# Weighings from turn 18, later output products for three groups, and key biases ahead of the second layer norm

### What is the reference?

```python
x = x + L0_xattn(layernorm(x), ctx)        # linear in x, plus the mean of ctx
x = x + L0_ffn(layernorm(x))               # 8 experts, one of them per token
# third step, H = 16 heads of DK = 64:
Q = layernorm(x) @ Wq.T + bq
K = ctx @ Wk.T + bk
V = ctx @ Wv.T + bv
attn = softmax(Q @ K.T / sqrt(DK))         # per head, over 6404 keys
x = x + concat_heads(attn @ V) @ Wo.T
x = x + L1_ffn(layernorm(x))               # a shared expert and 8 routed ones
```

### What was edited?

The weighing lags become 18, 19, 20 for groups 0, 1, 2 and 21 for the rest; the number of turns stays. For groups 0 to 2 the output product and its addition to x come 4 turns after the last weighing in place of 3. The key biases of heads 2 to 15 (`make_key_bias(1)`, 14 instructions of TensorE), which stood behind the scores of turn 0, go ahead of the turning of the second layer norm, and 12 warming products stand there in place of 36; VectorE's copy of these biases moves ahead of turn 0.

```diff
-WEIGH_LAGS = [STEPS + 6, STEPS + 7, STEPS + 8]
+WEIGH_LAGS = [STEPS + 5, STEPS + 6, STEPS + 7, STEPS + 8]

 OUTPUT_AT = {"invert": 0, "scale": 0, "turn": 2, "take": 2, "output": 3, "add": 3}
+EARLY_OUTPUT_AT = {"invert": 0, "scale": 0, "turn": 2, "take": 2, "output": 4, "add": 4}

 def groups_out(t, what):
-    at = lambda g: (LAST_BUT_ONE_AT if g == GROUPS - 2 else OUTPUT_AT)[what]
+    at = lambda g: (EARLY_OUTPUT_AT if g < len(WEIGH_LAGS) - 1 else LAST_BUT_ONE_AT if g == GROUPS - 2 else OUTPUT_AT)[what]
     return [g for g in range(GROUPS - 1) if (g + 1) * STEPS + weigh_lag(g) + at(g) == t]

@@ on_tensor
         make_key_bias(0)
-        keep_warm(nc, pv_ps, ones16, 36)
+        make_key_bias(1)
+        keep_warm(nc, pv_ps, ones16, 12)
         ln2.tensor(pe)
@@ on_tensor, in the loop over turns
                     scores(t, i)
-                if t == 0:
-                    make_key_bias(1)
                 if t in QUERY_AT:
@@ on_vector
         take_low(0)
+        take_key_bias(1)
 
         for t in range(TURNS):
@@ on_vector, in the loop over turns
                     maximum(t, i)
-                if t == 0:
-                    take_key_bias(1)
                 if t in QUERY_AT:
```

### What does the profiler show before the change?

How to read it: one execution, slowest core, us unless ns; L and a number is a source line. 1 busy time by engine, 2 the same in 40 slices (tenths; PEclk the granted TensorE clock), 3 DMA queues, 4 the chain that set the end, 5 groups by cost and what they waited for, 6 DMA issues and landing times.

```text
span 368.8 us, 10598 instructions; the slowest of 8 cores (366.6 to 368.8 us)
## 1 busy us (share of the span) xinstructions
PE 351.4 (95%) x4541; PEld 329.6 (89%) x4541; DVE 299.0 (81%) x415; ACT 260.0 (70%) x353; POOL 242.7 (66%) x160
## 2 busy tenths in 40 slices
PE   3979999989999999999999999999999999998997
PEld 2869899879998899889999999999999999898897
DVE  4722379979999899899988989898989889994643
ACT  3646669788777778777777778777777785894321
POOL 3627399038776867897777778667775776989500
PEclk9989999999999999999999999999999999999999
DMA  7999800700000000000000000000000004910000
GB/s 195 324 286 339 296 4 0 258 3 0 4 0 3 2 2 2 2 2 3 2 2 2 2 3 2 2 3 2 2 2 2 2 2 137 324 59 2 2 2 9
DMA packets 5296, 21.04 MB, mean 57 GB/s; under 512 B 873, under 2 KB 1282, under 8 KB 4866
## 3 DMA queue, kind: packets, MB, share of 16 engines
q1 hardware_dynamic: 5250, 20.37, 17.1%
HBM read 20.30 MB, written 0.07 MB: 55 GB/s over the span
## 4 chain that ended last, share of the span: by engine, by line
PE 80%; DVE 5%; ACT 4%; DMA 4%; POOL 2%; issue 2%; SPq 1%; DVEq 0%; ACTq 0%
PE psum L739 11%; PE psum L765 11%; PE psum L743 11%; PE psum L740 11%; PE psum L767 11%; PE psum L766 11%; DMA score_ring<-in_wk 4%; POOL score_ring L955 2%; PE psum L1206 2%; PE psum L511 2%; ACT score_ring L857 1%; DVE running_max L1012 1%; PE psum L133 1%; DVE score_ring L1054 1%; PE psum L498 1%
## 5 line engine op out<-in xcount | busy, mean ns | idle before, releaser
L955 POOL TENSOR_TENSOR score_ring<-score_ring 128x1024 f16<-128x1024 f32 (+1 forms) x100 | 186.0, 1864 | 77.6 <-ACT score_ring L867 77.3
L765 PE MATMUL psum<-ctx_h,score_ring 128*128 128x129 f16 x816 | 143.1, 221 | 0.4 <-POOL score_ring L955 0.3
L767 PE MATMUL psum<-ctx_h,score_ring 128*128 128x129 f16 x816 | 143.2, 220 | 0.0
L766 PE MATMUL psum<-ctx_l,score_ring 128*128 128x128 f16 x816 | 143.1, 218 | 0.0
L1054 DVE TENSOR_TENSOR score_ring<-score_ring,psum 128x1024 f32<-128x1024 f32 (+1 forms) x104 | 123.1, 1191 | 0.5 <-PE psum L781 0.5
L857 ACT ACTIVATE score_ring<-psum 128x1024 f32<-128x1024 f32 (+1 forms) x91 | 91.6, 1007 | 42.7 <-issue 27.3
L867 ACT ACTIVATE score_ring<-score_ring 128x1024 f32<-128x1024 f32 (+1 forms) x104 | 107.3, 1037 | 15.3 <-DVE score_ring L1054 14.2
L739 PE MATMUL psum<-region 128*128 128x256 f16 x408 | 111.3, 273 | 1.6 <-DVE running_max L1012 1.2
L743 PE MATMUL psum<-region 128*128 128x256 f16 x408 | 111.2, 273 | 0.2 <-DVE region L982 0.2
L740 PE MATMUL psum<-region 128*128 128x256 f16 x408 | 111.2, 273 | 0.0
L1012 DVE TENSOR_TENSOR running_max<-psum,running_max 128x1024 f32<-128x1024 f32 x77 | 94.1, 1223 | 19.7 <-ACT score_ring L857 16.4
(11 more groups left out here) (170 smaller groups left out, 366.2 us busy)
## 6 DMA issues: line engine op xcount, KB each, us to landing
ctx_raw<-in_up SPq DMA_DIRECT2D x1, 2304.0 KB, 10.6
region<-in_gate SPq DMA_DIRECT2D x1, 2304.0 KB, 11.0
region<-in_down SPq DMA_DIRECT2D x1, 2304.0 KB, 16.6
score_ring<-in_ctxT SPq DMA_DIRECT2D x5, 448.0 KB, 5.7
score_ring<-in_up SPq DMA_DIRECT2D x4, 512.0 KB, 16.2
score_ring<-in_down SPq DMA_DIRECT2D x4, 512.0 KB, 17.6
ctx_raw<-in_ctx_tiles SPq DMA_DIRECT2D x5, 384.0 KB, 17.3
ctx_raw<-in_ctx_tiles SPq DMA_DIRECT2D x3, 448.0 KB, 17.1
```

The source lines that it names most:

```text
L765: nc.tensor.matmul(out, high(t)[:, p], ops.ctx_h[:, tile, 0:AUG], start=begin, stop=False, skip_group_check=True)
L766: nc.tensor.matmul(out[:, 0:D], high(t)[:, p], ops.ctx_l[:, tile, :], start=False, stop=False, skip_group_check=True)
L767: last = nc.tensor.matmul(out, low(t)[:, p], ops.ctx_h[:, tile, 0:AUG], start=False, stop=end, skip_group_check=True)
L955: nc.gpsimd.tensor_tensor(low(t)[:, 0:w], slot(t)[:, 0:w], high(t)[:, 0:w], ALU.subtract).then_inc(rest_done, 1)
```

### How long did it take before?

| | before |
|---|---|
| median of 3 runs | 369.89 us (369.87 to 370.14) |
| the profiled execution, its own time | 370.63 us |
| span of its slowest core in the trace | 368.8 us (all cores: 366.6 to 368.8) |
| granted TensorE clock | 0.995 on that core, 1.000 on the others |
| busy share: TensorE, VectorE, ScalarE, GpSimd | 95%, 81%, 70%, 66% |
| chain that ended last, share of TensorE | 80% |

### What was expected?

TensorE, 95% busy, was taken to bound the kernel from turn 0 to the end of the weighings. The terms 1.3 + 0.25 + 0.8 - 0.15 gave 2.2 us less: 367.7 us, range 366.9 to 368.8.

### What happened to the run time?

New time over old: 0.9945, so faster.

| | before | after |
|---|---|---|
| median, 20 runs each | 370.15 us | 368.5 us |
| ratio, 95% interval | | 0.9945 (0.9929 to 0.9962) |
| profiled execution, slowest core's span | 368.8 us | 365.7 us |
| VectorE: second layer norm written to its last instruction (core 0) | 323.66 us | 321.19 us |

The account below looks back on a forecast made before the run.

Parts of the forecast that it names:

- Key biases: Ahead of the layer norm's turning: 14 instructions replace 24 warming products, turning some 0.15 us later, about 1.3 us gained.
- The strongest doubt: VectorE keeps its old pace in turns 3 to 12, early weighing delays maxima 0.5, third gap costs 1.0: about 370.6 us.
- Outputs: Output products of groups 0 and 1 wait 0.4 us each for ScalarE's copy; a turn more removes both: 0.8 us.
- First weighing: A weighing of about 1.36 us fits behind turn 18's scores, the next waits 0.7; about 0.25 us stays as gain.
- Third gap: Third turn without a weighing, ahead of group 3: TensorE runs ahead of VectorE, costing 0.15 us; two lost 0.2 in all.

### Why was the prediction right, and where its terms were off?

The forecast was 367.7 us, 2.2 less, from four terms. The median is 368.5 us; the measured ratio, 0.9945, is about 2.0 us less (1.4 to 2.6), and the trace shows 2.47 less from the second layer norm to the end. The main cause: TensorE, which is 95% busy and sets the time, is rid of two kinds of delay, the key biases between the scores of turns 0 and 1 and the waits of two output products. With the key biases of heads 2 to 15 moved into the place of warming products and the output products of groups 0 and 1 a turn later, and nothing else changed, the kernel took 367.01 us against 369.84, and 321.04 us in place of 323.66 from the layer norm to the end. That is the whole gain; the earlier start of the weighings, for which four lags came in place of three, takes 0.15 of it back.

The stretches in the table are between VectorE's copies that open a group's maxima (turns 13, 26, 39 and so on), the first from the end of the layer norm, on a core granted a clock of 1.00.

| term | forecast | shown | by |
|---|---|---|---|
| key biases in the place of 24 warming products | 1.3 | 1.28 | 27.36 to 26.08 us up to turn 13 |
| output products of groups 0 and 1 a turn later | 0.8 | 1.34 | alone: 206.54 to 205.20 us from turn 13 to 91 |
| first weighing a turn earlier | 0.25 | 0.18 | 13 to 26: 1.18 longer with 1.36 more work |
| third turn without a weighing | -0.15 | -0.34 | 52 to 65: 1.02 shorter with 1.36 less work |

**Key biases.** The step was that 1.48 us go from between the scores of turns 0 and 1, and that the biases cost only some 0.15 where warming products stood. It held, with 0.23 in place of the 0.15: the turning of the layer norm came 0.31 us after the rows were written (42.77 against 42.46) where it had come 0.08 after them (43.22 against 43.14). TensorE's turning and VectorE's writing of the rows, before and then after:

```profile
43.22 0.32 PE L172 MATMUL psum<-ident,scaled 128*128 128x128 f32 x1
42.80 0.34 DVE L154 TENSOR_SCALAR scaled<-x,ln_mv,ln_rstd 128x128 f32<-128x128 f32 x1
```

```profile
42.77 0.28 PE L175 MATMUL psum<-ident,scaled 128*128 128x128 f32 x1
42.12 0.34 DVE L157 TENSOR_SCALAR scaled<-x,ln_mv,ln_rstd 128x128 f32<-128x128 f32 x1
```

With the biases moved and all 36 warming products kept, the gain was gone: 27.42 us up to turn 13 (27.36 before). Nor would fewer warming products alone have given it, since the turning stood only 0.08 behind the rows. So it is an exchange of filler for work. With 12 warming products the clock granted to TensorE stayed at 1.00 from there on. The prediction took the warming products' 2.17 us over 36 as 0.06 each; 24 of them were worth 1.34, 0.056 each. The 2.17 include the modelled end of the last one, and the starts say it better: 36 between 41.21 and 43.22. The Trainium skill, page "TensorE: Matmul & The Clock Gate", section "Wait — 56ns, not 53.3ns?", has 55.6 ns from start to start for 128 columns at 2.4 GHz. The trace agrees: 2.01 us over 36 is 55.8 ns, at a granted clock of 1.00.

**The strongest doubt.** VectorE, nearly without a pause in turns 3 to 12, might have kept its pace. It did not need to catch up: it had stood idle for 1.13 us ahead of turn 1's maxima, and after the change it went from turn 0's maxima to turn 1's at once (46.79 and 1.35 long, then 48.10). With the key biases alone moved, the stretch from turn 13 to turn 91 stayed at 206.53 us (206.54 before), so nothing was taken back later either.

**Outputs, the term that was off most.** The step was that a turn more takes away two waits of an output product for ScalarE's copy, and that a wait costs the idle time that the row of waits names, 0.4 us twice. The first half held, the size did not. With the output products of groups 0 and 1 alone put a turn later, the stretches with them (26 to 39 and 39 to 52) became 0.67 and 0.63 shorter, and turns 13 to 91 1.34. Here are TensorE and its weight loads before, around group 0's output product, and the same after:

```profile
124.31 0.27 PE L743 MATMUL psum<-region 128*128 128x256 f16 x1
124.99 0.71 PE L793 MATMUL psum<-value_out,weighted 128*128 128x128 f32 x4 [0.41 <-ACT weighted L889]
125.54 0.22 PE L765 MATMUL psum<-ctx_h,score_ring 128*128 128x129 f16 x1
```

```profile
124.20 0.10 PEld L743 LDWEIGHTS psum<-region 128*128 128x128 f16 x1
124.99 0.52 PEld L793 LDWEIGHTS psum<-value_out,weighted 128*128 128x128 f32 x4 [0.69 <-ACT weighted L889]
```

```profile
123.53 0.27 PE L746 MATMUL psum<-region 128*128 128x256 f16 x1
123.64 0.61 PE L796 MATMUL psum<-value_out,weighted 128*128 128x128 f32 x4
124.09 0.22 PE L768 MATMUL psum<-ctx_h,score_ring 128*128 128x129 f16 x1
```

```profile
123.53 0.53 PEld L796 LDWEIGHTS psum<-value_out,weighted 128*128 128x128 f32 x4
```

Two things are not in the 0.41. First, a scores product is shown as 0.27 us busy, while in a stream the next one starts 0.11 after it (123.53 to 123.64); idle time is counted only from the 0.27 on, so 0.16 more is lost, 0.57 in all (124.31 to 124.99, less 0.11). Second, without a wait the loads of the output product's weights start at 123.53, 0.11 ahead of the product, under the last scores; with the wait, loads and product start together at 124.99, because what ScalarE copies (`weighted`) is itself the weight. The product then holds TensorE for 0.55 (124.99 to 125.54) and not 0.45 (123.64 to 124.09). 0.57 and 0.10 make the 0.67. The Trainium skill, page "TensorE: Matmul & The Clock Gate", section "Step-by-step: what each phase is for", says that TensorE pulls weight loads ahead of products that still run; the trace agrees, with 0.11 us after and none before, where the load had to wait itself.

**First weighing.** The step was that it fits behind turn 18's scores, that the next one waits 0.7 for its low half, and that 0.25 of its 1.36 us stays. The waits came as 0.21 and 0.66, both on GpSimd's low halves, and 0.18 stayed. Before:

```profile
80.19 0.27 PE L743 MATMUL psum<-region 128*128 128x256 f16 x1
84.11 0.22 PE L767 MATMUL psum<-ctx_h,score_ring 128*128 128x129 f16 x1
84.32 0.28 PE L739 MATMUL psum<-region 128*128 128x256 f16 x1
```

From start to start TensorE lost 1.19 us ahead of turn 19's scores (80.19 to 81.49, less 0.11), and after the change 0.37 and 0.82 ahead of the first two weighings (78.23 to 78.71 and 81.27 to 82.20): the idle time has only moved, from the maximum to the low halves. What went is a smaller delay that no row names: 0.21 between the first weighing's last product and the next scores, where 0.05 stands after (80.01 to 80.06).

**Third gap.** The prediction read 0.2 for two turns without a weighing out of the row of waits, and took 0.15 for one more. But the row holds the wait of one of the two turns only. The third one took 0.34. Of that 0.31 is seen on TensorE's starts: from one score to the next 0.42 passes in place of 0.11, at each such turn, before and after, and a row names 0.15 of it as idle: again the modelled end hides 0.16 of a wait. The new lags alone, without the later outputs, made the stretch from turn 13 to 91 0.84 us longer: 0.34 for the gap and 0.67 for a third output product that then waits, less 0.18.

The errors pull opposite ways: outputs 0.54 more than forecast, gap and first weighing 0.26 less. That the sum was off by only 0.27 us is in part luck.

### What carries over to other kernels?

Where products run in a stream, read a wait from start to start: the idle time in a row begins at a modelled end, and here left out 0.16 us of each wait behind a scores product; a further 0.10 was lost where the awaited data were a product's weights. Where an engine is kept busy by filler, work costs little, if as much filler goes as work comes: here 0.23 us for 1.48. And when a change has several parts, run them one by one: here the part that gave it its name cost 0.15 us of what the other two brought.

### What was not expected of the hardware?

The clock granted to TensorE differed between two occasions, and two chips, with the same work: 0.99 to 1.00 on every core where the kernel before took 369.84 us, and 0.966 to 0.996 where it took 377.67. With the output products alone put a turn later, it fell on core 0 in the middle of a stretch of unbroken work; in the windows below the columns are PE, PEld, DVE, ACT, POOL, granted clock, DMA share and GB/s:

```profile
54.00:58.00 4.00, 4.00 (x40) 3.63 (x38) 4.00 (x10) 3.77 (x9) 4.00 (x3) 1.00 0.01 4
58.00:62.00 4.00, 4.00 (x34) 3.48 (x32) 3.79 (x8) 3.42 (x7) 4.00 (x3) 0.85 0.00 0
62.00:66.00 4.00, 4.00 (x36) 3.59 (x35) 3.75 (x7) 3.53 (x9) 2.08 (x2) 0.92 0.43 138
66.00:70.00 4.00, 3.94 (x36) 3.34 (x35) 3.83 (x11) 3.12 (x7) 0.00 (x0) 1.00 0.96 364
```

The 0.85 and 0.92 are means: from 58.9 to 63.7 us the granted clock was 0.81, and on either side 1.00. TensorE is shown busy for all of 54 to 66 us, through the fall and the rise, so it was not idleness that lowered the clock. What did, and whether it lies with the chip or the occasion, is left open.
